# Attention and the second expert layer in one block of programs, the first routing cut to 22 vector operations, scores moved ahead of values and turns

## The chip, the cores and the metric

One Trainium2 chip, one NeuronCore of it. The time is device microseconds of one launch. The engines are PE (TensorE, with PEld for its weight loads), DVE (VectorE), ACT (ScalarE), POOL (GpSimd) and SP (SyncE, which only issues DMAs here). Each runs its own program in order and meets the others at semaphores.

## The reference, cut to what matters

Input x is 2 x 1024 tokens of 128 numbers. Four layers follow each other, each with a residual add: a gated linear recurrence, a grouped mixture of 16 experts, a recurrence with gelu over 1024 steps, and the layer of this case, `_L1_ffn_ref`:

```python
scores = jnp.einsum('bhsk,bhtk->bhst', Q[..., :KPH], K) / math.sqrt(KPH)   # 16 heads, KPH = 4
attn = jax.nn.softmax(scores, axis=-1)
ao = jnp.einsum('bhst,bhtv->bhsv', attn, V)
mla_out = ao @ o_w + o_b
probs = jax.nn.softmax(mla_out @ router_w + router_b, axis=-1)              # 8 experts
topw, topi = jax.lax.top_k(probs, TOPK)                                     # TOPK = 2
topw = topw / (topw.sum(-1, keepdims=True) + 1e-08)
h1 = gelu(einsum(mla_out, w1) + b1); h2 = einsum(h1, w2) + b2               # 128 -> 256 -> 128
return hs + 0.3 * sum over the two picked experts of topw * h2
```

## The kernel before, in words

`build` runs the layers one after the other; `attention_experts` holds the last one. It has two blocks of programs, `attention` and `gelu_experts`. All engines meet at the end of a block.

**The attention loop.** The work is cut into 256 units (8 groups of 4 heads, two query halves each, 16 units in a half), all engines walk over t = 0 to 279. At t, PE makes the `scores` of unit t (two matmuls into a pair of PSUM banks; there are two pairs, in turn), DVE takes `maximum(t)` of that pair, one reduction of 128 x 1024. 21 units later (LAG) PE makes the same scores turned round with the maximum subtracted (`weights`), ACT takes their exponent (two `exponent` a unit), and PE multiplies them by the values (`values`, in pieces). At the end of a half ACT copies the summed outputs from bank 7 (`take_outputs`); the first `values` of the next half waits for this copy (`ot_done`). Some units later PE turns the copied outputs (`turn_outputs`) into a bank pair, and DVE divides them (`outputs`, two instructions). Before the change, at such a unit PE turns first, then does `weights`, then `scores`; DVE does `outputs` and then `maximum`.

**Batch 0's routing, hidden in batch 1's attention.** The first batch of 1024 tokens has its attention by t = 155. From t = 156 PE makes its projections and (t = 168, LOGIT_AT) its router logits. DVE then does the routing between its maxima, by `steps_at`: softmax, all-pairs comparisons (`compare`, 15 instructions), counting, the place of each token in blocks of 128 sorted by expert (`place_step`; PE's prefix products at t = 182), then which expert each of the 23 blocks belongs to (k = 30 to 33, which ends in `of_done`), the biases of these blocks (34 to 38), and the weights (`weight_step`). That is 55 DVE instructions from t = 168 to 196. POOL sends the tokens to their places in DRAM (`moe_in`).

**SP's queue.** SP's program waits for `of_done`, loads the weights of the first six blocks, and only then loads the sorted tokens back:

```python
            sp.wait_ge(of_done, 1)
            for j in range(WRING):          # WRING = 6
                weights_in(j)               # reads the expert's number, then one DMA of 256 KB
            sp.wait_ge(sent, 16 * TOPK * TB)
            xin = moe_in.rearrange("(b p) d -> p b d", p=P)
            for q in range(QUADS):          # QUADS = 6
                end = min(4 * q + 4, BLOCKS)
                sp.dma_start(xb[:, 4 * q:end, :], xin[:, 4 * q:end, :]).then_inc(blocks_in, 16)
```

PE turns these tokens in `turn_blocks(q)` at t = 257, 260, 263, 268, 271 and 274 (BLOCKS_AT), after the last scores; each waits for all six loads (`pe.wait_ge(blocks_in, 16 * QUADS)`) and stands at the head of PE's work of that t.

**The sorted blocks.** After the loop PE runs 23 blocks through their experts (`up`, `down`, ACT's gelu in `hidden`), and among them makes batch 1's projections and logits; DVE routes batch 1 between `block_outputs`. Behind block 12 ACT takes the exponent of batch 1's probabilities (`probabilities(1)`), with a table load before and after it.

**The dense products.** The second block, `gelu_experts`, runs batch 1 through all 8 experts (16 dense units: `up` 2 matmuls of 512 columns, `down` 8 of 128), adds batch 0's gathered outputs, and stores.

Of the kernel before, what the change touches and what calls it, by code (L numbers as in the profile page):

```python
# [1034 lines left out]
def attention_experts(nc, own, a, m, ps, out):  # L1035
# [10 lines left out]
        "pr": sb("e_pr", [P, NT, E1]), "tot": sb("e_tot", [P, TB]), "beats": sb("e_beats", [P, TB, E1 * E1]),  # L1046
# [6 lines left out]
    with ExitStack() as inner:  # L1053
        attention(nc, inner, a, m, ps, e)
    gelu_experts(nc, own, a, m, ps, e, out)
# [5 lines left out]
STEPS_ALL = 17  # L1061
STEPS_PLACE = 38
STEPS_WEIGHT = 44
STEPS_FIRST = 46
# [4 lines left out]
EXP_AT = 171  # L1069
PLACE_AT = 182  # L1070
# [4 lines left out]
def steps_at(t):  # L1075

    if t == LOGIT_AT:
        return range(0, 1)
    if t == LOGIT_AT + 1:
        return range(1, 3)  # L1080
    if EXP_AT + 2 <= t < EXP_AT + 10:
        return range(3 + 2 * (t - EXP_AT - 2), 5 + 2 * (t - EXP_AT - 2))
    if t == PLACE_AT:
        return range(19, 20)
    if PLACE_AT < t <= PLACE_AT + 14:
        return range(20 + 2 * (t - PLACE_AT - 1), min(22 + 2 * (t - PLACE_AT - 1), STEPS_FIRST + 1))
    return range(0)


def route_step(nc, link, k, e, b, logits, done, free=None):  # L1090
# [3 lines left out]
    pr, tot, beats, rk, pick = e["pr"][:, tiles], e["tot"][:], e["beats"][:], e["rk"][:], e["pick"][:]  # L1094
    flat = lambda t: t.rearrange("p i e -> p (i e)")
    wide = tot.rearrange("p (i o) -> p i o", o=1).broadcast_to([P, TB, E1])
    if k == 0:
        ins = nc.vector.tensor_tensor(pr, logits.rearrange("p (i e) -> p i e", e=E1),
                                      e["rb"][:].rearrange("p (o e) -> p o e", o=1).broadcast_to([P, TB, E1]), ALU.add)
        if free is not None:  # L1100
            ins.then_inc(free, 1)
            link.eng.wait_ge(free, done["logits"])
        else:
            link(ins)
    elif k == 1:
        link(nc.vector.tensor_reduce(tot, pr, AX, ALU.max))
    elif k == 2:
        nc.vector.tensor_tensor(pr, pr, wide, ALU.subtract).then_inc(done["arg"], 1)
    elif k == 3:
        link.eng.wait_ge(done["ex"], b + 1)  # L1110
        link(nc.vector.tensor_reduce(tot, pr, AX, ALU.add))
    elif k == 4:
        link(nc.vector.reciprocal(tot, tot))
    elif k == 5:
        link(nc.vector.tensor_tensor(pr, pr, wide, ALU.mult))
    elif k < 14:
        link(compare(nc, pr, beats, E1, range(k - 6, k - 5)))
    elif k == 14:
        link(count(nc, rk, beats, E1))
    elif k == 15:  # L1120
# [84 lines left out]
def pair_uses():  # L1205

    units, turns, blocks, n = {}, {}, {}, 0
    for t in range(T_END + 3):
# [12 lines left out]
        if t < ALL_UNITS:  # L1221
            units[t] = n
            n += 1
# [961 lines left out]
```

## Time and profile before

| | us |
|---|---|
| three runs, median (lowest to highest) | 1351.73 (1350.53 to 1355.93) |
| profiled execution | 1350.67 |
| its span | 1348.9 |
| attention loop, first to last maximum | 883.87 to 1218.07 |
| rest of the loop, without scores | to 1244.2 |
| sorted blocks | 1244.2 to 1278.56 |
| dense products | 1279.36 to 1346.2 |

In the timelines a line is a run of like instructions: start, length, engine, line, count, and in brackets how long the engine was idle before them and who released it. A length of x8 maxima is from the start of the first to the end of the last.

### The profile page before, as it was taken

How to read it: one execution, taken by the hardware profiler on the slowest of the kernel's cores; microseconds unless marked ns; L12 is line 12 of the kernel's file. 1: busy time of each engine (PE TensorE's matmuls, PEld its weight loads, DVE VectorE, ACT ScalarE, POOL GpSimd, SP SyncE). 2: the span in 40 equal slices, each digit the busy share in tenths (PEclk: the TensorE clock that was granted, in tenths of full speed). 3: DMA queues.
4: the chain of work that ended last, by engine and by line, in shares of the span. 5: the costliest groups of instructions: out<-in, count | busy, mean ns of one | idle time of the engine just before them, and what ended most of it. 6: DMA issues, size and time to landing. Idle time of an engine off the chain costs nothing. (4 is left out here: it accounts for less than half of the span.)

```text
span 1348.9 us, 32532 instructions
## 1 busy us (share of the span) xinstructions
PE 1275.6 (95%) x12093; PEld 822.8 (61%) x12111; DVE 871.8 (65%) x2851; ACT 766.2 (57%) x3896; POOL 107.3 (8%) x162
## 2 busy tenths in 40 slices
PE   5798989999999999999999999999999997999898
PEld 3575658888788887888866666533322332233766
DVE  5896895555555554555544442599999979992224
ACT  3101215555555555555555555459998876988542
POOL 0361000000000000000000000050000001210040
PEclk9898989999999999999999999999999989999999
DMA  2001120001000000000000000110000001010621
GB/s 56 0 1 36 36 62 26 19 25 54 14 20 25 25 23 10 25 25 19 8 2 2 2 2 2 51 30 15 5 2 1 1 1 54 19 53 2 178 63 48
DMA packets 33695, 35.24 MB, mean 26 GB/s; under 512 B 5497, under 2 KB 28353, under 8 KB 33537
## 3 DMA queue, kind: packets, MB, share of 16 engines
q1 hardware_dynamic: 31680, 30.28, 7.7%
q0 software_dynamic: 1024, 2.10, 0.5%
q8 instruction: 95, 1.56, 0.5%
q10 hardware_dynamic: 832, 0.79, 0.2%
q14 instruction: 64, 0.52, 0.1%
HBM read 27.26 MB, written 5.11 MB: 24 GB/s over the span
## 5 line engine op out<-in xcount | busy, mean ns | idle before, releaser
L798 PE MATMUL banks<-c_fill,c_A 128*128 128x320 f16 (+1 forms) x1760 | 422.5, 282 | 0.0
L1008 DVE TENSOR_TENSOR c_h<-c_hall,c_h 128x2 f16<-128x2 f32 x1024 | 164.1, 160 | 321.5 <-ACT c_hall L773 321.5
L771 ACT ACTIVATE c_h<-banks 128x2 f16<-128x2 f32 x1024 | 176.4, 172 | 278.4 <-PE banks L845 274.0
L1855 DVE TENSOR_REDUCE d_mx<-banks 128x2 f32<-128x1024 f32 x256 | 298.5, 1216 | 15.9 <-PE banks L1643 13.2
L1437 ACT ACTIVATE d_ex<-banks 128x512 f32<-128x512 f32 x512 | 271.6, 603 | 36.4 <-PE banks L1670 31.8
L848 PE MATMUL banks<-c_h,c_A 128*128 128x2 f16 x1024 | 181.7, 177 | 0.0
L813 PE MATMUL banks<-xT,wt 128*128 128x128 f32 x768 | 179.1, 315 | 0.0
L840 PE MATMUL banks<-c_h,c_A 128*128 128x2 f16 x1024 | 178.6, 174 | 0.0
L773 ACT ACTIVATE c_hall<-banks 128x2 f32<-128x2 f32 x1024 | 177.2, 173 | 0.0
L1683 PE MATMUL banks<-d_ex,d_vs 128*32 128x256 f32 x2048 | 166.0, 397 | 9.3 <-ACT d_ot L1468 9.2
L775 ACT ACTIVATE c_hq<-banks 128x2 f16<-128x2 f32 x1023 | 171.2, 167 | 0.0
L845 PE MATMUL banks<-c_hq,c_A 128*128 128x2 f16 x1023 | 170.9, 167 | 0.0
L841 PE MATMUL banks<-c_h,c_A 128*128 128x2 f16 x1024 | 167.2, 163 | 0.0
L798 PEld LDWEIGHTS banks<-c_fill,c_A 128*128 128x128 f16 x1760 | 158.7, 102 | 0.0
L840 PEld LDWEIGHTS banks<-c_h,c_A 128*128 128x128 f16 x1024 | 97.9, 96 | 68.8 <-ACT c_h L771 51.6
L848 PEld LDWEIGHTS banks<-c_h,c_A 128*128 128x128 f16 x1024 | 97.9, 96 | 38.8
L813 PEld LDWEIGHTS banks<-xT,wt 128*128 128x128 f32 x768 | 119.3, 195 | 0.0
L1670 PE MATMUL banks<-d_qm,d_rows 32*128 32x512 bf16 x512 | 115.2, 387 | 0.4 <-ACT d_ex L1437 0.4
L845 PEld LDWEIGHTS banks<-c_hq,c_A 128*128 128x128 f16 x1023 | 97.6, 95 | 28.3
L1643 PE MATMUL banks<-d_rows 32*128 32x512 bf16 x512 | 100.5, 389 | 12.1 <-DVE d_mx L1855 9.0
L841 PEld LDWEIGHTS banks<-c_h,c_A 128*128 128x128 f16 x1024 | 100.7, 98 | 0.0
L1643 PEld LDWEIGHTS banks<-d_rows 32*128 32x128 bf16 x512 | 24.2, 91 | 116.6 <-DVE d_mx L1855 71.6
(299 smaller groups left out, 1686.8 us busy)
## 6 DMA issues: line engine op xcount, KB each, us to landing
wt<-in_moe SPq DMA_DIRECT2D x64, 192.0 KB, 2.4
r_wr<-in_moe SPq DMA_DIRECT2D x23, 256.0 KB, 2.9
e_wt<-in_moe SPq DMA_DIRECT2D x8, 256.0 KB, 2.6
d_rows<-d_part SPq DMA_DIRECT2D x96, 8.0 KB
moe_in<-ident SPq DMA_DIRECT2D x1, 1472.0 KB, 6.8
r_xb<-moe_in SPq DMA_DIRECT2D x5, 256.0 KB, 4.0
moe_out<-r_yb SPq DMA_DIRECT2D x5, 256.0 KB, 3.4
x<-in_x SPq DMA_DIRECT2D x4, 256.0 KB, 4.3
```

Source lines behind the costliest of these rows:

```text
L771: nc.scalar.activation(h1[:, s, :], guess(s), ACT.Gelu, scale=1.0 / ZSCALE).then_inc(h1_done, 1)
L773: nc.scalar.activation(hall[:, :, t], full(s), ACT.Gelu, scale=1.0 / ZSCALE).then_inc(hf_done, 1)
L775: nc.scalar.activation(hq[:, s, :], full(s), ACT.Gelu, scale=1.0 / ZSCALE).then_inc(hq_done, 1)
L798: nc.tensor.matmul(ps[6 - 2 * (s // HALF)][:, P:P + n], A12[:, 0, :], fill[:, 0:n], start=False, stop=True, skip_group_check=True)
L813: nc.tensor.matmul(ps[2 * bool(up) + i // 2][:, P * (i % 2):P * (i % 2) + P], wt[:, u % WR, int(bool(up)), :], xT[:, t:t + P], start=True, ...
L840: nc.tensor.matmul(z, A12[:, 1, :], h1[:, prev, :], start=False, stop=True, skip_group_check=True)
L841: nc.tensor.matmul(z, A12[:, 0, :], h1[:, prev, :], start=False, stop=True, skip_group_check=True)
L845: nc.tensor.matmul(guess(s), A12[:, 0, :], (hq if t else h1)[:, prev, :], start=False, stop=True, skip_group_check=True).then_inc(guess_ps, 1)
L848: nc.tensor.matmul(z, A12[:, 0, :], h2[:, prev, :], start=False, stop=True, skip_group_check=True).then_inc(z_ps, 1)
L1437: nc.scalar.activation(ex[:, op % NE, :], slot(EXPS[op])[:], ACT.Exp, scale=0.5).then_inc(slot_out, 1)
L1683: mm = nc.tensor.matmul(ps[7][32 * hh:32 * hh + 32, c:c + 256], vs[:, n % 2, tt, hh, :], ex[:, (HG * k + hh) % NE, c:c + 256], start=(tt = ...
L1855: nc.vector.tensor_reduce(mx[:, g % 2, kh, tile, 2 * heads:2 * heads + 2], banks[:, pair(use):pair(use) + 2, :], AX, ALU.max).then_inc(pai ...
```

## The change

1. `gelu_experts` is gone as a block of its own; its programs stand behind those of `attention` in the same block. Its tiles lie over ones that are free by then. PE's first dense product (`dense_up(0)`) stands after `down` of block 21, ahead of that of block 22.
2. Routing: the two best experts are found by the largest logit, a tie-break, masking and the largest again (`pick_step`, 12 operations), with no comparisons and without the softmax; one operation makes `hit`, nine the places: 22 in all, one at a t, from t = 168 to 193 (PICK_AT, HIT_AT, PLACED_AT). PE's prefix products are at t = 184.
3. What is left of the routing moves behind the last maximum: `block_experts` (six operations, ending in `of_done`) to t = 256, `block_biases` and the first of `weight_step` to t = 258, ACT's exponent from t = 171 to 262, the rest to t = 268. In the second batch the exponent's input (`arg`) is made after the 12 picks; ACT still takes it behind block 12.
4. In a unit PE makes the scores first in every case; the first `values` of a half is moved behind the scores of the next t (`values_late`); `turn_outputs` stands behind `weights`; DVE does `maximum` and then `outputs`.

SP's program is the same up to its end, where the dense stage's loads and stores are added. The core of the diff:

```diff
-EXP_AT = 171
-PLACE_AT = 182
+EXP_AT = 262
+PLACE_AT = 184
+PICK_AT = {t: k for k, t in enumerate((168, 169, 171, 172, 173, 174, 175, 176, 177, 178, 180, 181))}
+HIT_AT = 182
+PLACED_AT = {t: k for k, t in enumerate((184, 185, 187, 188, 189, 190, 191, 192, 193))}
 BLOCKS_AT = {257: 0, 260: 1, 263: 2, 268: 3, 271: 4, 274: 5}
...
+def values_late(unit):
+    return [(k, piece) for k, piece in values_at(unit) if k % TB == 0 and piece == 0]
...
+    elif k == 6:
+        link(nc.vector.scalar_tensor_tensor(out=rest, in0=e["pick"][:, 0], scalar=-3e38, in1=pr, op0=ALU.mult, op1=ALU.add))
+    elif k == 7:
+        link(nc.vector.tensor_reduce(best, rest, AX, ALU.max))
+    else:
+        second = k > 7
+        pick = e["pick"][:, 1 if second else 0]
+        part = k - 8 if second else k - 2
+        if part == 0:
+            link(nc.vector.tensor_tensor(pick, rest if second else pr, over(best if second else tot), ALU.is_equal))
+        elif part == 1:
+            link(nc.vector.tensor_tensor(pick, pick, desc.rearrange("p (o e) -> p o e", o=1).broadcast_to([P, TB, E1]), ALU.mult))
+        elif part == 2:
+            link(nc.vector.tensor_reduce(best, pick, AX, ALU.max))
+        else:
+            link(nc.vector.tensor_tensor(pick, pick, over(best), ALU.is_equal))
...
+            def block_experts():
+                step(nc.vector.tensor_tensor(square, first(nb[:], E1), upto, ALU.mult))
+                step(nc.vector.tensor_reduce(en[:], square, AX, ALU.add))
+                step(nc.vector.tensor_tensor(every, first(en[:], BLOCKS), last(number, E1), ALU.is_le))
+                step(nc.vector.tensor_reduce(of[:], every, AX, ALU.add))
+                step(nc.vector.tensor_scalar(of[:], of[:], float(E1 - 1), None, ALU.min))
+                nc.vector.tensor_copy(of_i[:], of[:]).then_inc(of_done, 1)
...
-                if turn_at(t) is not None:
-                    turn_outputs(turn_at(t))
-                elif t < ALL_UNITS:
+                if t < ALL_UNITS:
                     scores(t)
+                for k, piece in values_late(unit - 1):
+                    values(k, piece)
...
-                if turn_at(t) is not None and t < ALL_UNITS:
-                    scores(t)
+                if turn_at(t) is not None:
+                    turn_outputs(turn_at(t))
                 for k, piece in values_at(unit):
-                    values(k, piece)
+                    if (k, piece) not in values_late(unit):
+                        values(k, piece)
...
+                if j == BLOCKS - 2:
+                    dense_up(0)
...
+                if t == ALL_UNITS:
+                    block_experts()
+                if t == ALL_UNITS + 2:
+                    weight_step(nc, step, 0, e, 0, route)
+                    block_biases()
+                if t == EXP_AT + 6:
+                    for k in range(1, 11):
+                        weight_step(nc, step, k, e, 0, route)
+                    both_weights()
             outputs(HALVES - 1)
             block_outputs(0)
             block_outputs(1)
             ve.wait_ge(logit_ps, 1)
-            for k in range(3):
-                route_step(nc, step, k, e, 1, ps[1][:, 0:TB * E1], route)
+            pick_step(nc, step, 0, e, 1, desc, ps[1][:, 0:TB * E1], logits_read, 0)
+            pick_step(nc, step, 1, e, 1, desc)
+            for k in range(2, 6):
+                pick_step(nc, step, k, e, 1, desc)
             block_outputs(2)
-            for k in range(3, 10):
-                route_step(nc, step, k, e, 1, None, route)
+            for k in range(6, PICKS):
+                pick_step(nc, step, k, e, 1, desc)
+            weight_step(nc, step, 0, e, 1, route)
             block_outputs(3)
```

## Rows read from the trace of the kernel before

**Rows 1.** The page: busy time of the engines, and DVE's costliest group.

```profile
PE 1275.6 (95%) x12093; PEld 822.8 (61%) x12111; DVE 871.8 (65%) x2851; ACT 766.2 (57%) x3896; POOL 107.3 (8%) x162
...
L1855 DVE TENSOR_REDUCE d_mx<-banks 128x2 f32<-128x1024 f32 x256 | 298.5, 1216 | 15.9 <-PE banks L1643 13.2
```

**Rows 2.** Timeline of DVE over one half of 16 units, from maximum(65).

```profile
961.27 9.43 DVE L1855 TENSOR_REDUCE d_mx<-banks 128x2 f32<-128x1024 f32 x8
971.08 1.22 DVE L1855 TENSOR_REDUCE d_mx<-banks 128x2 f32<-128x1024 f32 x1 [0.39 <-PE banks L1643]
972.45 0.26 DVE L1868 RECIPROCAL d_rs<-banks 128x16 f32<-128x16 f32 x1
...
972.99 8.01 DVE L1855 TENSOR_REDUCE d_mx<-banks 128x2 f32<-128x1024 f32 x7
...
992.18 0.26 DVE L1868 RECIPROCAL d_rs<-banks 128x16 f32<-128x16 f32 x1
```

**Rows 3.** Timeline of PE and ACT at the end of that half.

```profile
969.31 0.62 ACT L1468 COPY d_ot<-banks 128x512 f32<-128x512 f32 x1
...
970.08 0.64 PE L1683 MATMUL banks<-d_ex,d_vs 128*32 128x256 f32 x8 [0.67 <-ACT d_ot L1468]
...
970.65 0.39 PE L1643 MATMUL banks<-d_rows 32*128 32x512 bf16 x2
...
971.75 0.65 PE L1693 MATMUL banks<-ident,d_ot 128*128 128x128 f32 x4
```

**Rows 4.** Windows, columns PE, PEld, DVE, ACT, POOL, clock, DMA: 29 units with routing, 29 without.

```profile
1102.61:1150.16 47.55, 36.16 (x369) 10.14 (x369) 44.85 (x86) 33.05 (x62) 8.82 (x17) 0.93 0.13 43
1154.26:1189.55 35.29, 33.01 (x360) 10.42 (x354) 34.08 (x34) 32.11 (x62) 12.42 (x21) 1.00 0.08 25
```

**Rows 5.** Timeline of DVE: two that lead to of_done, and a lone routing instruction.

```profile
1131.47 0.34 DVE L1936 TENSOR_TENSOR r_big<-r_en,r_con 128x184 f32<-128x184 f32 x1
...
1133.57 0.18 DVE L1942 CAST r_of_i<-r_of 128x23 int32<-128x23 f32 x1
...
1145.31 0.28 DVE L1894 TENSOR_REDUCE e_w<-r_big 128x16 f32<-128x128 f32 x1
```

**Rows 6.** Timeline of SP's issues, and the landing times of the sorted tokens.

```profile
1134.75 5.96 SPq L1374 DMA_DIRECT2D r_wr<-in_moe  x6
1187.61 3.23 SPq L1383 DMA_DIRECT2D r_xb<-moe_in  x6
...
DMA to landing us min/median/max: 2.9/4.2/5.6
```

**Rows 7.** Timeline where the scores end: PE's first turn_blocks, DVE's last maximum.

```profile
1217.91 0.66 PE L1740 MATMUL banks<-ident,r_xb 128*128 128x128 f32 x4
1218.11 0.17 DVE L1862 TENSOR_TENSOR d_mtop<-d_mx 128x16 f32<-128x16 f32 x1
```

**Rows 8.** Timeline of the sorted blocks around the second batch's exponent.

```profile
1259.14 0.22 DVE L1098 TENSOR_TENSOR e_pr<-banks,e_rb 128x64 f32<-128x64 f32 x1 [1.44 <-PE banks L1720]
...
1262.45 0.69 DVE L1961 COPY r_yb<-banks 128x512 f32<-128x512 f32 x1 [2.58 <-PE banks L1761]
1262.65 1.28 ACT L1454 ACT_TABLE_LOAD   x1
...
1263.94 0.26 ACT L1454 ACTIVATE e_pr<-e_pr 128x64 f32<-128x64 f32 x1
1264.22 1.28 ACT L1508 ACT_TABLE_LOAD   x1
```

**Rows 9.** Timeline and chain of waits where the second block begins.

```profile
1277.19 0.71 PE L1761 MATMUL banks<-r_wr,r_hb 128*128 128x128 f32 x4 [0.27 <-ACT r_hb L1461]
...
1279.39 5.37 PE banks L2067 x8
...
1286.55 1.72 PE banks L2067 x4
```

**Rows 10.** PE after a long wait: timeline, and windows with its clock.

```profile
40.21 0.64 PE L299 MATMUL banks<-ident,ksq 128*128 128x128 f32 x4 [4.26 <-ACT ksq L230]
...
40.21:44.00 3.79, 3.79 (x20) 3.79 (x21) 1.24 (x2) 1.17 (x2) 0.00 (x0) 0.56 0.00 0
```

More of the change, by code:

```diff
@@ L1053, in attention_experts @@
     with ExitStack() as inner:
-        attention(nc, inner, a, m, ps, e)
-    gelu_experts(nc, own, a, m, ps, e, out)
+        attention(nc, inner, a, m, ps, e, out)
 BLOCKS = (TOPK * T + E1 * (P - 1)) // P
@@ L1101, in route_step @@
             ins.then_inc(free, 1)
[L1102 removed]
+            link.eng.wait_ge(free, use + 1)
         else:
@@ L1261, in spread_at, with attention @@
     return t + 4 if t + 4 < len(SPREADS) else 0
-def attention(nc, own, a, m, ps, e):
+def attention(nc, own, a, m, ps, e, out):
     sb, sem = scoped(nc, own)
@@ L1508, in _ @@
                     nc.scalar.preload_act_table(ACT.Gelu)
+            for u in range(DENSE):
+                n, c = dense(u)
+                if u >= 2:
+                    act.wait_ge(y_ps, u - 1)
+                for h in range(2):
+                    act.wait_ge(h_ps, 2 * u + h + 1)
+                    nc.scalar.activation(act_[:, u % 2, h, :], ps[2 * (u % 2) + h][:], ACT.Gelu,
+                                         bias=b1[:, 2 * n + h:2 * n + h + 1]).then_inc(act_done, 1)
+                if 5 <= u < 5 + NC:
+                    q = u - 5
+                    act.wait_ge(cT_ps, q + 1)
+                    nc.scalar.copy(combT[:, CH * q:CH * q + CH], ps[6 + q % 2][0:E1, :]).then_inc(cT_done, 1)
         @block.gpsimd
@@ new lines, in dense_down @@
+            def dense_down(u):
+                n, c = dense(u)
+                pe.wait_ge(act_done, 2 * u + 2)
+                if u < 2:
+                    pe.wait_ge(hb_done, 2 * BLOCKS)
+                if u >= 2:
+                    pe.wait_ge(acc_done, u - 1)
+                for i in range(4):
+                    for h in range(2):
+                        mm = nc.tensor.matmul(ps[4 + u % 2][:, P * i:P * i + P], act_[:, u % 2, h, P * i:P * i + P],
+                                              wt[:, n % 2, 2 + h, :], start=(h == 0), stop=(h == 1))
+                mm.then_inc(y_ps, 1)
@@ L1819, in _ @@
                     logits(1, ps[1]).then_inc(logit_ps, 1)
+            for u in range(DENSE):
+                if u + 1 < DENSE:
+                    dense_up(u + 1)
+                if 4 <= u < 4 + NC:
+                    turn_shares(u - 4)
+                if u in (9, 10):
+                    b2_product(u - 9)
+                if u >= DENSE - HALF:
+                    b2_product(HALF + u - DENSE + HALF)
+                dense_down(u)
         @block.vector
@@ new lines, in block_biases @@
+            def block_biases():
+                step(nc.vector.tensor_tensor(one[:], first(name, BLOCKS), last(of[:], E1), ALU.is_equal))
+                for h in range(2):
+                    step(nc.vector.tensor_tensor(every, one[:], first(b1[:, h::2], BLOCKS), ALU.mult))
+                    ins = nc.vector.tensor_reduce(bb[:, h], every, AX, ALU.add)
+                    if h == 0:
+                        step(ins)
+                ins.then_inc(bias_done, 1)
+                ve.wait_ge(bias_done, 1)
@@ L2128, in _ @@
             for u in range(DENSE):
-                n, c = unit(u)
+                n, c = dense(u)
                 ve.wait_ge(y_ps, u + 1)
```

367 lines of the change are left out of this document (140 added, 227 removed).

## The prediction

> **What bounds the kernel now.** I read the page first. It says PE 95% busy and DVE 65% [rows 1], but PE runs filler products in the long recurrence before, so that share decides nothing here; the change touches only what lies behind 883 us, and there I went by timelines, stage by stage.
>
> In the attention loop DVE is the pace. One half is 16 maxima; from one reciprocal to the next it takes 992.18 - 972.45 = 19.73 us [rows 2]. A run of seven maxima takes 8.01 us and one takes 1.22, so the step of a maximum is (8.01 - 1.22) / 6 = 1.13 us, and 16 of them are 18.1. The other 1.6 us of a half is: the wait of 0.39 us before the maximum at 971.08 (with the overlap of neighbours that it breaks, 0.47), the two instructions of `outputs` with a short wait for PE's turn (from 971.08 to the maximum at 972.99 is 1.91, so 0.78 over the step), 0.29 behind POOL's maxima (the run of eight takes 9.43 where 1.22 + 7 x 1.13 = 9.14 would do), and 0.08 for the top. PE is close behind: 33.01 of 35.29 us, ACT 32.11 [rows 4]. The 0.39 has a cause that can be seen: ACT copies the outputs at 969.31, PE's values wait for it until 970.08, and the scores that DVE needs stand behind those values, at 970.65 [rows 3].
>
> Behind the last maximum PE alone sets the pace: it goes from `turn_blocks` at 1217.91 [rows 7] through 21 units, the sorted blocks and the dense products almost without a pause, and the chain of waits that ends last is PE from 1279.39 on [rows 9]. So whatever holds PE after 1217.91 is paid in full.
>
> **Part 1, scores ahead of values and turns.** In a half, today the steps around the turn are 1.60 (from the maximum before, which starts at 961.27 + 9.43 - 1.22 = 969.48 [rows 2], to 971.08), 1.91 and 1.14 us. After: the scores of the ninth unit go out as soon as their bank pair is free, at about 969.6, ahead of the waiting values, and are there when DVE wants them: 1.13. Then PE has to do two pieces of values and the weights before the next scores (values from 970.08, 0.57 each, weights 0.31: scores at 971.5, DVE can start at 971.93 instead of 971.74): 1.32. Then maximum, `outputs` in 0.5, and scores that can start only when that maximum has freed its pair: 1.70. Sum 4.15 against 4.65: 0.5 us a half. Turns with scores behind them are at t = 42, 58, ... 250, 14 of them: 14 x 0.5 = 7.0 us. Bounds: 0.2 a half if PE or ACT keeps DVE waiting elsewhere (3), 0.69 if the 0.19 doesn't appear (9.7).
>
> **Part 2, the routing between the maxima.** The 29 units from 1102.61 to 1150.16 take 47.55 us; the like 29 units without routing take 35.29 [rows 4]: 12.3 us for 52 routing instructions, their gaps and the stall at the prefix products. After, 19 remain in this stretch. One of them costs its own time and 0.04: a lone one of 0.28 widened its step by 0.32 [rows 5], and 64-element ones take 0.22 [rows 8]; 19 x 0.26 = 4.9, and 0.5 for the unit whose scores wait for the bank pair behind the prefix products: 5.4. Gain 12.3 - 5.4 = 6.9, say 6.8 with the exponent taken out of ACT here. The units 156 to 171 before it are held by PE's projections and logits, which stay: nothing. Bounds 4 (clock drops of PE as now, 0.93 over this stretch) and 9.
>
> **Part 3, `of_done` moved to t = 256.** What of the 33 other instructions goes behind the last maximum finds DVE idle. But SP's program has not changed, and it waits for `of_done` before it loads six expert weights and then the sorted tokens, for which PE's `turn_blocks(0)` at t = 257 waits. Today the tokens are issued at 1187.61 [rows 6] and used at 1217.91 [rows 7], 30 us later. After, counted from the same DVE moment:
> - `block_experts` begins at the end of the top, 1218.28 [rows 7], and is six instructions of 0.17 to 0.34 [rows 5], 1.46 in all with five gaps of 0.035: `of_done` at 1219.9.
> - SP's six weights: from the end of the cast, 1133.75 [rows 5], to the end of the last issue, 1134.75 + 5.96 = 1140.71 [rows 6]: 7.0 us, to 1226.9.
> - six token loads: the last is issued at 1190.24 and lands 5.6 later, 8.2 us after the first began [rows 6]: 1235.1, with the semaphore 1235.3.
>
> PE gets there at 1217.91, so it stands 17.4 us, and so does all behind it: the weights of 21 units (ACT has nothing then), the turns, DVE's copies, `block_biases` and `arg` at t = 258, ACT's exponent at 262. The work of the 21 units is not shortened by the wait. Bounds: 15 if the last tokens land like the median (4.2) in a freer queue, 20 if 1.5 MB of weights just ahead of them hold them up by another 2 to 3.
>
> **Part 4, the clock.** After a wait of 4.26 us PE ran at half rate: granted clock 0.56 over 40.21 to 44.00 [rows 10], that is mostly 1.2 GHz of the two levels. In the tail PE has hardly any slack, so about 4 us at half rate cost 2.0. Bounds 1 (ACT paces part of it) and 4 (twice as long).
>
> **Part 5, the sorted blocks.** The second batch's exponent waits for `arg`. DVE starts that routing at 1259.14, does six operations to 1260.7, the copy at 1262.45, six picks and the subtraction at 0.26 each: `arg` at 1264.9. Today ACT loads the table at 1262.65 and takes the exponent at 1263.94 [rows 8]. The load has no wait of its own, so it stays there; the exponent moves to 1264.95, the second load and the gelu behind it by 1.0 us, and PE, which waits for that gelu, by as much: +1.0. Bounds 0 and 1.3.
>
> The Trainium skill (ScalarE: Activation LUTs, section What ACT_TABLE_LOAD costs) puts a drain of about 1380 ns behind each table load of about 1283 ns. The trace has the 1.28 and begins the exponent 0.01 us behind it, so I go by the trace. By the page's figure the exponent could start only at 1265.3 in either kernel, the late `arg` would cost nothing, and my sum would be 1.0 lower.
>
> **Part 6, the seam.** Today the last `down` starts at 1277.19 and ends near 1277.9, the block ends, PE's dense products begin at 1279.39 and the first two units take 5.37 us [rows 9], where two at full rate take 2 x 1.72 = 3.44: the first `dense_down` at 1284.76. After, `dense_up(0)` (1.72) fills the wait before the last `down`: 1276.8 + 1.72 + 0.6 + 1.72 = 1280.9. Gain 3.8: 1.5 of seam, 1.9 of clock, 0.4 of a wait for ACT. Bounds 1.9 (the clock drops anyway) and 3.9. The gathers of batch 0 wait for the last store, as now, and are used 40 us later: nothing.
>
> **Sum.** -7.0 - 6.8 + 17.4 + 2.0 + 1.0 - 3.8 = +2.8. On the profiled execution's 1350.67 us (span 1348.9 and 1.8 around it) that is 1353.5, 0.1% over the median of the runs, 1351.73. What a measurement of this kernel can tell from no change is about 0.5%, 6.8 us: 1345.0 to 1358.5 is "the same". The bounds add up to 1344.1 and 1367.
>
> **The rivals.**
> - *The loop gives little.* PE was 94% busy in clean halves and ACT 91% [rows 4]; if they, not DVE, hold the half once its two stalls are gone, parts 1 and 2 give their lower bounds, 7 instead of 13.8: 1360.3, slower. For it: the nearness of the three. Against it: PE's waits that I can name fall too.
> - *No stall at 257*, the faster side. If the tokens were loaded before the weights, or landed within the time PE needs anyway, parts 3 and 4 are gone: 1353.5 - 19.4 = 1334. It decides from a wait under 10 us on (1345). Against it: SP's order is written out, and 7.0 us of issue alone are on the record. For it: only that I have misread which waits stand where.
> - *The loop gives more*: the 0.19 doesn't appear and routing gives 9: 1353.5 - 2.7 - 2.2 = 1348.6, with a short half-rate stretch and quick landings down to 1344.
> - *The change doesn't do what it says*: the maxima behind the prefix products and logits stall as today and the routing saves only DVE time that PE needed; this is inside the first rival.
>
> **Chances.** My sum 0.58 (same 0.54, slower 0.04); the loop gives little 0.18 (slower); no stall 0.12 (faster); the loop gives more 0.10 (same 0.06, faster 0.04); something worse, a longer queue of DMAs, 0.02 (slower). Together: faster 0.16, same 0.60, slower 0.24. The likeliest case's own range is 1349 to 1358. The range 1344 to 1361 leaves out the case of no stall and the upper end of the first rival.
>
> **What the profile after would show.** Part 1: a half of 19.2 us between reciprocals and no idle time before the ninth maximum. Part 2: single small DVE instructions between maxima and 29 units in about 39 to 41 us. Part 3: PE idle for about 17 us before the first turn of the sorted tokens, released by a DMA, with SP's weights and tokens issued back to back just before; without it I am wrong by more than the rest together. Part 4: clock below 1 for some 4 us behind it. Part 5: ACT idle about 1 us between table load and exponent. Part 6: no idle PE between last `down` and first dense product, and a first pair at 1.72 us each.

## The result and the profile after

| | before | changed |
|---|---|---|
| median of 20 runs each, us | 1350.67 (1343.34 to 1355.93) | 1354.02 (1346.33 to 1358.67) |
| ratio | | 1.0035, 95% interval 1.0019 to 1.0051 |
| profiled execution (span) | 1350.67 (1348.9) | 1353.23 (1351.4) |

The changed kernel is 0.2 to 0.5% slower: clear of noise by its interval, yet within the 0.5% that I called no change, and its median is 0.5 us from the 1353.5 that was predicted. The changed kernel run again at another time (experiment 8) gave 1.0016 (0.9991 to 1.0041). The near-standstill hides two large terms of opposite sign. By the start times of the same instructions in both traces:

| stretch | before | changed | |
|---|---|---|---|
| maxima of t = 0 to 155 | 188.93 | 185.31 | -3.6 |
| t = 155 to 172 (projections, logits, first picks) | 29.81 | 30.96 | +1.15 |
| t = 172 to 201 (the rest of batch 0's routing) | 47.55 | 38.97 | -8.6 |
| t = 201 to 255 | 66.70 | 65.50 | -1.2 |
| last maximum to the first `turn_blocks` | 1.05 | 18.48 | +17.4 |
| from there to the first `up` | 26.32 | 28.30 | +2.0 |
| first `up` to the first `dense_down` | 40.37 | 36.13 | -4.2 |
| first `dense_down` to the end | 64.26 | 64.27 | 0.0 |

The rows sum to +2.9; the loop began 0.35 earlier (883.52 against 883.87), which leaves the 2.6 us between the two profiled executions.

The page of the changed kernel, to be read against [rows 1]: busy times have hardly moved (PE +1.2 us, DVE -2.8), and the chain of what ended last, which was all PE and 5% of the span long in the kernel before, now goes back through the wait to SP, the load and DVE's maxima.

```profile
PE 1276.8 (94%) x12111; PEld 823.3 (61%) x12111; DVE 869.0 (64%) x2836; ACT 767.6 (57%) x3896; POOL 107.4 (8%) x162
...
PE 19%; DVE 12%; issue 2%; ACT 1%; POOL 1%; DMA 1%; SPq 1%; DVEq 0%; POOLq 0%; ACTq 0%
```

DVE over a half of the loop, timeline of the changed kernel (it answers to [rows 2]):

```profile
959.89 11.94 DVE L1960 TENSOR_REDUCE d_mx<-banks 128x2 f32<-128x1024 f32 x10
971.75 0.25 DVE L1973 RECIPROCAL d_rs<-banks 128x16 f32<-128x16 f32 x1
...
972.32 6.88 DVE L1960 TENSOR_REDUCE d_mx<-banks 128x2 f32<-128x1024 f32 x6
...
991.05 0.25 DVE L1973 RECIPROCAL d_rs<-banks 128x16 f32<-128x16 f32 x1
```

From reciprocal to reciprocal it is 991.05 - 971.75 = 19.30 us, where it was 19.73. (A reciprocal is the first of the two instructions of `outputs`, once a half.) The ten maxima ahead of the reciprocal now form one run: the 0.39 us of idle time is gone. PE shows why, in its timeline of the same half, to be read against [rows 3]: the scores of 968.26 stand ahead of the values, which no longer wait for ACT's copy, and `turn_outputs` at 970.71 follows the scores of 970.17.

```profile
968.26 0.39 PE L1688 MATMUL banks<-d_rows 32*128 32x512 bf16 x2 [0.22 <-DVE d_mx L1960]
968.71 0.64 PE L1728 MATMUL banks<-d_ex,d_vs 128*32 128x256 f32 x8
...
970.17 0.39 PE L1688 MATMUL banks<-d_rows 32*128 32x512 bf16 x2
...
970.71 0.66 PE L1738 MATMUL banks<-ident,d_ot 128*128 128x128 f32 x4
```

Four windows of the changed kernel (start, end and length, then the busy time of PE, PEld, DVE, ACT and POOL, PE's granted clock as a share of full speed, and the DMA share): 29 units with routing, 29 without (both against [rows 4]), then the first 5 us behind the stall and all that follows it up to the first `up`.

```profile
1099.79:1138.76 38.97, 34.65 (x369) 10.52 (x365) 37.73 (x53) 32.30 (x62) 7.99 (x16) 0.98 0.03 10
1142.96:1177.35 34.39, 33.64 (x360) 10.87 (x356) 33.93 (x34) 31.92 (x62) 12.43 (x21) 1.00 0.06 20
...
1222.73:1227.80 5.07, 5.07 (x29) 1.82 (x29) 2.47 (x7) 2.17 (x4) 0.00 (x0) 0.50 0.00 0
1222.73:1251.03 28.30, 27.54 (x256) 10.32 (x256) 8.85 (x26) 21.77 (x43) 0.00 (x0) 0.91 0.01 1
```

Routing now costs 38.97 - 34.39 = 4.58 us over its clean neighbour, where it cost 12.26. DVE's timeline shows a routing operation standing alone between two maxima: the step from 1122.35 to 1123.74 is 1.39 us, 0.26 over the 1.13 of a bare one.

```profile
1122.35 1.23 DVE L1960 TENSOR_REDUCE d_mx<-banks 128x2 f32<-128x1024 f32 x1
1123.49 0.21 DVE L2009 TENSOR_TENSOR r_big<-r_nb,r_con 128x64 f32<-128x64 f32 x1
1123.74 1.22 DVE L1960 TENSOR_REDUCE d_mx<-banks 128x2 f32<-128x1024 f32 x1
```

Then the stall, in the timeline of all engines (it answers to [rows 5 to 7]). DVE's cast of the list of experts ends at 1207.31; SP issues six weights, and behind them the tokens; PE's first turn of these stood still for 17.12 us, released by that load.

```profile
1207.13 0.18 DVE L2028 CAST r_of_i<-r_of 128x23 int32<-128x23 f32 x1
1208.32 5.92 SPq L1387 DMA_DIRECT2D r_wr<-in_moe  x6
1214.28 4.47 SPq L1396 DMA_DIRECT2D r_xb<-moe_in  x6
...
1222.73 1.11 PE L1785 MATMUL banks<-ident,r_xb 128*128 128x128 f32 x4 [17.12 <-DMA r_xb<-moe_in]
```

The timeline around the second batch's exponent, against [rows 8]. The table load runs at 1269.46 without waiting for anything; the exponent then waits 0.98 us for DVE's `arg` (L1115), and PE behind it idles 3.32 us.

```profile
1269.46 1.28 ACT L1478 ACT_TABLE_LOAD   x1
...
1271.46 0.23 DVE L1115 TENSOR_TENSOR e_pr<-e_pr,e_tot 128x64 f32<-128x64 f32 x1
1271.72 0.26 ACT L1478 ACTIVATE e_pr<-e_pr 128x64 f32<-128x64 f32 x1 [0.98 <-DVE e_pr L1115]
1272.00 1.28 ACT L1532 ACT_TABLE_LOAD   x1
...
1273.97 0.71 PE L1806 MATMUL banks<-r_wr,r_hb 128*128 128x128 f32 x4 [3.32 <-ACT r_hb L1485]
```

And the seam, in PE's timeline, against [rows 9]: the two first dense products (L1856) lie on both sides of the last `down`, take 1.72 us each from start to start, and PE doesn't idle between the last `up` (L1797) and the first `dense_down` (L1868): 4.84 us. In the kernel before it was 8.80, the two last lines here.

```profile
1282.32 0.68 PE L1797 MATMUL banks<-r_xbT,r_wr 128*128 128x128 f32 x4 [0.58 <-DMA r_wr<-in_moe]
1283.28 1.88 PE L1856 MATMUL banks<-d_mla,e_wt 128*128 128x512 f32 x4
1285.00 0.61 PE L1806 MATMUL banks<-r_wr,r_hb 128*128 128x128 f32 x4
1285.44 1.88 PE L1856 MATMUL banks<-d_mla,e_wt 128*128 128x512 f32 x4
1287.16 1.95 PE L1868 MATMUL banks<-e_wt,d_vs 128*128 128x128 f32 x16
...
1275.80 0.68 PE L1752 MATMUL banks<-r_xbT,r_wr 128*128 128x128 f32 x4 [0.82 <-DMA r_wr<-in_moe]
1284.60 1.95 PE L2077 MATMUL banks<-e_wt,e_act 128*128 128x128 f32 x16
```

### The profile page after: what moved, and what is told of

It is laid out like the page before. It is cut to its first block and busy times, and to the rows that moved or that the text cites. A ratio compares the mean times of both kernels' runs of the same rounds, so it can differ in the third digit from the quotient of the medians.

```text
span 1351.4 us, 32531 instructions
## 1 busy us (share of the span) xinstructions
PE 1276.8 (94%) x12111; PEld 823.3 (61%) x12111; DVE 869.0 (64%) x2836; ACT 767.6 (57%) x3896; POOL 107.4 (8%) x162
## 5 line engine op out<-in xcount | busy, mean ns | idle before, releaser
L845 PEld LDWEIGHTS banks<-c_hq,c_A 128*128 128x128 f16 x1023 | 97.5, 95 | 29.8
```

The lines of the kernel that those rows point to most:

```text
L845: nc.tensor.matmul(guess(s), A12[:, 0, :], (hq if t else h1)[:, prev, :], start=False, stop=True, skip_group_check=True).then_inc(guess_ps, 1)
```

## The experiments

"The stretch" below always means the time between starts of the same instructions as in the table above. Experiments 1 to 4 ran together (the kernel before had a median of 1346.37 us there), 5 to 8 together on the same chip at another time (1351.91), 9 and 10 on another chip (1349.5). Between these groups only stretches, spans and ratios are compared. A stretch comes from the one profiled execution of each kernel.

**1. The tokens loaded first.** SP's two steps change places; nothing else does.

```diff
-            sp.wait_ge(of_done, 1)
-            for j in range(WRING):
-                weights_in(j)
             sp.wait_ge(sent, 16 * TOPK * TB)
             xin = moe_in.rearrange("(b p) d -> p b d", p=P)
             for q in range(QUADS):
                 ...
+            sp.wait_ge(of_done, 1)
+            for j in range(WRING):
+                weights_in(j)
```

> The changed kernel with one edit in SP's program: the sorted tokens are loaded before the wait for of_done and the six expert weights, not behind them. Theory (the wait of 17.1 us before turn_blocks(0), and the clock behind it, are the whole cost of moving of_done to t = 256): about 19 us less than the changed kernel, 15.5 to 16.5 us less than the kernel before on the same chip, no idle PE before the first turn of the sorted tokens, and the stretch from there to the first sorted block back from 28.3 to 26.3 us. Rival (behind the tokens the weights are late as well, so that the wait only moves to the first up of the sorted blocks): weights are issued until about 1214 and land by 1217, up(0) comes at about 1232, so nothing is to be seen there; if the rival holds, the gain is under 12 us and PE waits for a DMA before the first up.

Measured: 1336.35 us (1332.33 to 1338.81), ratio 0.9917 (0.9886 to 0.9948), span 1333.3. SP's and PE's timelines of this kernel:

```profile
1175.67 3.28 SPq L1393 DMA_DIRECT2D r_xb<-moe_in  x6
1208.11 5.91 SPq L1387 DMA_DIRECT2D r_wr<-in_moe  x6
...
1205.33 0.66 PE L1785 MATMUL banks<-ident,r_xb 128*128 128x128 f32 x4
```

The tokens are issued 30 us ahead of their use and the last of them has landed at 1183.96, the stall is gone (last maximum to first turn 1.29 us instead of 18.48), and so is the half rate behind it (first turn to first `up` 26.31 instead of 28.30). Together 19.2 us; the span is 18.1 shorter, because PE ran at half rate behind the exponent here (below). Beside the kernel before, the span is 15.6 us shorter, as expected (15.5 to 16.5), but the medians differ by 10.0 us and the ratio means 7 to 15: the runs of the kernel before were low in this group (1346.37 against 1349.5 and more in the others), and why isn't known. The weights, now issued at 1208.11, are not missed at the first `up`, 1231.64. So the place of one wait in SP's queue, not the time of the six instructions, cost what the change had won.

**2. The list of experts made at t = 194 again.** The other way to take the same wait away: SP as in the changed kernel, `block_experts` back among the maxima.

```diff
-                if t == ALL_UNITS:
+                if t == 194:
                     block_experts()
```

> The changed kernel with block_experts at t = 194, behind the last place step, and SP's program as it is. Theory: the stall goes as well, since the tokens are then issued 70 us before they are used; the six instructions cost DVE 1.5 to 1.7 us in one unit among the maxima, so it is 17 to 18 us faster than the changed kernel and 1 to 2 us slower than the kernel with the tokens first. Rival (the cost at t = 257 is not of_done but the burst of small DVE work or something else of the tail): the stall stays.

Measured: 1337.56 us (1328.22 to 1339.16), ratio 0.9917 (0.9883 to 0.9951), span 1336.1. Its window over t = 172 to 201:

```profile
1100.41:1140.67 40.26, 33.30 (x369) 10.37 (x363) 39.02 (x58) 32.43 (x62) 8.86 (x17) 1.00 0.11 31
```

The stall and the half rate are gone as in experiment 1 (1.29 and 26.31 us), though the tokens still stand behind the weights in SP's queue: what mattered is when `of_done` comes, and the times of the two cures can't be told apart. (The tokens are issued at 1177.68, 30 us ahead of their use and not 70 as expected: they wait for POOL's sends as well.) The window is 1.3 us longer than the changed kernel's 38.97: this is all that the move had to gain.

**3. The seam's product back behind the last `down`**, on top of experiment 1.

```diff
-                if j == BLOCKS - 2:
-                    dense_up(0)
...
+            dense_up(0)
```

> The kernel with the tokens first, and dense_up(0) behind the last down of the sorted blocks instead of ahead of it. One block of programs still. Theory A (most of the 4.0 us gained at the seam is the end of the block, 1.5, and the clock that it lets drop, 1.9; the early product only fills a wait of about 0.5 us for ACT): 0.4 to 1.0 us slower than the kernel with the tokens first. Theory B (it is the early product that keeps PE busy enough): the clock drops in the first dense units, 2 to 3 us slower.

Measured: 1336.96 us (1333.55 to 1337.74), ratio 0.9916 (0.9886 to 0.9945), span 1335.8. PE's timeline here:

```profile
1266.19 0.68 PE L1797 MATMUL banks<-r_xbT,r_wr 128*128 128x128 f32 x4 [1.19 <-DMA r_wr<-in_moe]
...
1267.59 0.71 PE L1806 MATMUL banks<-r_wr,r_hb 128*128 128x128 f32 x4 [0.27 <-ACT r_hb L1485]
1268.14 3.60 PE L1856 MATMUL banks<-d_mla,e_wt 128*128 128x512 f32 x8
1271.57 1.95 PE L1868 MATMUL banks<-e_wt,d_vs 128*128 128x128 f32 x16
```

From the last `up` to the first `dense_down` it is 1271.57 - 1266.19 = 5.38 us against 4.84 in experiment 1 and 8.80 before. So of the seam only 0.54 us belongs to the early product; 3.42 come from having one block of programs: the pair of products follows the last `down` at once and takes 3.43 us at full rate where it took 5.21 (1279.39 to 1284.60 in the kernel before), and the 1.49 us of idle time ahead of it are gone. (From the 27th of ACT's 46 `hidden` instructions on, the difference to experiment 1 is 16.12 - 15.10 = 1.0 us, but 0.4 to 0.5 of that lies ahead of the seam: the last `up` waited 1.19 us for its weights here and 0.80 there.) The medians of 1 and 3 can't tell differences of this size.

**4. The order of a step undone** in the changed kernel: turns, scores, weights, values; `outputs` ahead of `maximum`.

```diff
-                if t < ALL_UNITS:
+                if turn_at(t) is not None:
+                    turn_outputs(turn_at(t))
+                elif t < ALL_UNITS:
                     scores(t)
-                for k, piece in values_late(unit - 1):
-                    values(k, piece)
...
-                if turn_at(t) is not None:
-                    turn_outputs(turn_at(t))
+                if turn_at(t) is not None and t < ALL_UNITS:
+                    scores(t)
                 for k, piece in values_at(unit):
-                    if (k, piece) not in values_late(unit):
-                        values(k, piece)
+                    values(k, piece)
...
+                if turn_at(t) is not None:
+                    outputs(turn_at(t))
                 if t in BLOCKS_AT:
                     blocks_turned(BLOCKS_AT[t])
...
-                if turn_at(t) is not None:
-                    outputs(turn_at(t))
```

> The changed kernel with part 4 of the change undone: turn ahead of weights and scores, the first values of a half in its own unit, outputs ahead of the maximum. Theory: a clean half goes back from 19.31 to 19.73 us, 11 clean halves and two or three in the routing, so 4.6 to 6 us slower than the changed kernel; and the idle DVE at t = 170 (1.32 and 1.04 us there in the changed kernel) shrinks by about 1 us, so 4 to 5 us net. Rival (the order is worth nothing outside the profiled places, PE and ACT take it back in the tail): under 2 us.

Measured: 1360.83 us (1356.98 to 1369.11), ratio 1.0098 (1.0064 to 1.0131), span 1367.2. The loop's maxima take 325.73 us against 320.74: +3.7 for t = 0 to 155, +1.3 for 201 to 255, +0.2 for 172 to 201, and -0.2 for 155 to 172, where the changed kernel had lost 1.15 to the kernel before. The order undone doesn't give that loss back here; experiment 10 comes back to it. Of the 15.8 us between the spans 2.7 more lie before the loop and 1.2 at the exponent (half rate for 3.4 us there); 6.6 are a surprise behind the stall. Its window from the first turn to the first `up`, and the first 24 us of it:

```profile
1230.67:1265.58 34.91, 34.24 (x255) 11.64 (x256) 8.85 (x26) 22.22 (x43) 0.00 (x0) 0.67 0.00 1
1230.67:1254.50 23.83, 23.24 (x140) 7.61 (x145) 4.62 (x12) 13.09 (x25) 0.00 (x0) 0.51 0.00 1
```

PE came out of a stall of 17.59 us at half rate and stayed there for 23 us, where it stayed for 5 in the changed kernel: 8.6 us over the kernel before instead of 2.0.

**5. The exponent two blocks later**, on top of experiment 1.

```diff
-                if j == 12:
+                if j == 14:
                     probabilities(1)
```

> As e1_tokens_first, with the exponent and normalizing of the second routing (probabilities(1)) put into the sorted blocks' stream at product 14 instead of 12, so that DVE's chain up to the exponent's argument has two blocks more. Theory: ScalarE's 0.98 us between the table load and the exponent is the wait for that argument; it is gone here, the stretch from the first up to the 27th hidden block goes from 22.26 to 21.3 us, the kernel is about 1.0 us faster than e1 (span 1332.3, ratio near 0.991). Rival: the weights of the routing, which follow the exponent on DVE, come later by two blocks and the downs or dense products wait for them, or ScalarE's later load of the table falls where a hidden block is wanted sooner: no gain, or slower by 0.5 to 1 us than e1.

Measured: 1334.22 us (1332.62 to 1336.45), ratio 0.9893 (0.9857 to 0.9929), span 1331.0. (Moving the exponent shifts the 27th hidden block ahead of it, so that the 22.26 of the expectation can't be compared; the sum from the first `up` to the first `dense_down` can: 35.23 against 37.36.) ACT's and PE's timelines of this kernel:

```profile
1251.85 1.28 ACT L1478 ACT_TABLE_LOAD   x1
1253.14 0.26 ACT L1478 ACTIVATE e_pr<-e_pr 128x64 f32<-128x64 f32 x1
...
1255.39 0.71 PE L1806 MATMUL banks<-r_wr,r_hb 128*128 128x128 f32 x4 [1.57 <-ACT r_hb L1485]
```

ACT's wait of 0.98 us is gone, and the exponent follows its table load within 0.01 us again. The gain is 2.1 and not 1.0, for PE, idle for 1.57 us instead of 3.32, didn't fall to half rate behind it. In experiment 1 it did:

```profile
1255.00:1258.40 3.40, 3.40 (x19) 3.40 (x18) 0.00 (x0) 1.19 (x5) 0.00 (x0) 0.53 0.48 107
```

**6. The first dense product in the wait for the tables**, on top of experiment 5.

```diff
-                if j == BLOCKS - 2:
+                if j == 14:
                     dense_up(0)
```

> As e5_exponent_behind_14, with the first dense product (dense_up(0)) moved from ahead of the last blocks to product 14, behind the exponent on the queues. Theory: TensorE idles 2.4 us there for the blocks that ScalarE doesn't activate during its two table loads and the exponent; the dense product of 1.7 us fills that, so that only the 0.46 us that it hid at its old place comes back: 1.2 us faster than e5, and TensorE's idle there falls to under 1 us. Its granted clock may stay full there, which would be worth another 1.2 us. Rival: TensorE's stream is in order and ScalarE is the bound there: the product delays the next ups, hidden blocks come later by as much, and the time is that of e5 or up to 1.7 us more.

Measured: 1332.37 us (1331.04 to 1332.95), ratio 0.9876 (0.984 to 0.9911); 1.85 us under experiment 5 on the same chip. From the first `up` to the first `dense_down` it takes 33.56 us against 35.23, so 1.7 of the product's 1.72 came back; the spans agree at 1331.0 and 1331.1, because the loop began 1.7 us later in this execution. PE's timeline:

```profile
1254.77 1.88 PE L1856 MATMUL banks<-d_mla,e_wt 128*128 128x512 f32 x4
1257.12 0.71 PE L1806 MATMUL banks<-r_wr,r_hb 128*128 128x128 f32 x4 [0.47 <-ACT r_hb L1485]
```

This is the best of the study: 1.2% under the kernel before.

**7. Filler in the stall.** The changed kernel with idle products ahead of the first `turn_blocks`.

```diff
+                if t == ALL_UNITS + 1:
+                    take_pair(TURNED[0])
+                    for _ in range(64):
+                        idle_product(ps[pair(TURNED[0])])
                 if t in BLOCKS_AT:
                     turn_blocks(BLOCKS_AT[t])
```

> The changed kernel, with 64 idle products of 512 columns (about 0.215 us each, 13.8 us in all; they compute nothing that is used) ahead of the turns of the first sorted block, where TensorE stands for 17.1 us. It leaves nothing out. Theory: the stall is the wait for the tokens' rows, so its length stays (first turn 17 to 18.5 us behind the last maximum), but TensorE doesn't come out of it at half rate: from the first turn to the first up 26.3 us as in the kernel before instead of 28.3 (changed kernel) and 34.9 (order undone), 2 us or more faster than the changed kernel, and less spread between executions. Rival: the half rate behind the stall is not a matter of TensorE's idleness (it comes with the burst of transfers and of the turns): the stretch stays 28 us or more, and the time is the changed kernel's or longer.

Measured: 1354.60 us (1346.97 to 1358.52), ratio 1.0025 (0.9999 to 1.0052), span 1355.9. The stall has its length (18.38 us), and the stretch behind it is 29.09 us: my theory, in the form in which I gave it, fell. PE's first turn in its timeline:

```profile
1224.69 0.66 PE L1785 MATMUL banks<-ident,r_xb 128*128 128x128 f32 x4 [3.09 <-DMA r_xb<-moe_in]
```

and windows on what follows it:

```profile
1224.69:1226.50 1.81, 1.81 (x16) 0.86 (x16) 1.08 (x3) 0.80 (x2) 0.00 (x0) 0.94 0.00 0
1226.50:1233.30 6.80, 6.80 (x41) 2.13 (x39) 2.08 (x5) 4.02 (x8) 0.00 (x0) 0.51 0.01 2
```

The four turns take 0.66 us, full rate, and the half rate begins about 1.6 us behind their start and lasts 6.8. Either the 3.09 us still idle were enough, or PE's idleness isn't the cause. Experiment 9 asks this.

**8. The changed kernel again**, beside 5 to 7.

> The changed kernel as it is, once more, on the same chip as e5 to e7. Theory: ratio to before near 1.0035; the stretch from the first turn to the first up differs between executions by the time that TensorE is granted half rate behind the stall (5 us in the profiled execution of the changed kernel, 24 us in that of e4). Rival: the 24 us belong to the order undone alone; here it is again 28.3 us.

Measured: 1353.52 us (1346.95 to 1355.61), ratio 1.0016 (0.9991 to 1.0041), span 1353.8. Its window behind the stall:

```profile
1224.47:1252.68 28.21, 27.12 (x256) 10.31 (x257) 8.86 (x26) 21.77 (x43) 0.00 (x0) 0.91 0.00 1
```

The rival's figure: 28.2 us as in the first profiled execution. Two executions of this kernel agree at 28.2 to 28.3. Whether the 34.9 of experiment 4 belongs to its order or to chance, one profile of each can't tell; experiment 4's other runs lie between 1356.98 and 1365.78, most of them below its profiled one (1369.11).

**9. The stall filled to the end.** As experiment 7, with 78 products for 64.

> As e7_filler_in_the_stall with 78 idle products instead of 64 (16.8 us at 0.215 us each), so that nearly nothing is left of the 3.1 us that TensorE idled there behind the filler. It leaves nothing out. Theory: what put TensorE at half rate 2 us behind the turn in e7 was the 3.1 us that were left idle; with under 1 us left the stretch from the first turn to the first up is the 26.3 us of the kernel before (29.1 in e7, 28.3 in the changed kernel), and the time about 2 us less than the changed kernel's. Rival: the half rate comes with what runs behind the stall, whatever TensorE did before; the stretch stays at 28 us or more.

Measured: 1354.24 us (1345.50 to 1355.73), ratio 1.0035 (1.0022 to 1.0048), span 1343.7. Windows from the first turn to the first `up`, and on the wait before it, from the last maximum on:

```profile
1215.43:1241.75 26.32, 25.56 (x256) 9.87 (x257) 8.85 (x26) 21.66 (x43) 0.00 (x0) 1.00 0.00 1
1197.00:1215.43 18.43, 18.31 (x96) 7.87 (x88) 2.85 (x9) 1.83 (x4) 1.22 (x5) 1.00 0.58 168
```

With PE busy for 18.31 of 18.43 us of the wait the clock stays at 1.00 and the stretch is 26.32 us, as in the kernel before. That speaks for the idle time as the cause, and so do the profiles of experiments 1, 2, 3, 5, 6 and 10: no stall, and 26.31 to 26.33 us in each. It doesn't settle it: this execution had a high clock everywhere (mean 0.993, and 1.00 from 100 to 200 us, where the changed kernel's had 0.93), so the full clock here may be of that execution. The timed runs don't show the 2 us either: 1.0035 stands beside the changed kernel's 1.0035 and 1.0016, though with intervals of 0.0013 to 0.0025 to either side, 2 to 3 us, they could hardly have. The profiled execution was the lowest of its eight, and most of its shortness, 6 to 8 us, lies before the loop even begins (first maximum at 877.44 against 883.52 and 885.34). What holds the seven others up isn't known.

**10. Experiment 1 with the order undone**, which prices the order without the stall. Edit: those of experiments 1 and 4 together.

> e1_tokens_first (SP loads the tokens ahead of its wait for the list of experts, so no stall) with the order of one step as in the kernel before: turns, then scores, then weights, then values. It prices the order alone, without the stall's uncertain clock. Theory: half a block of the loop is 19.7 us instead of 19.3 and its programs up to the last maximum take 5 us more (325.7 against 320.7 as in e4 against the changed kernel), the rest as in e1: span 1338.3, ratio to before 0.995. Rival: in e4 the order also lengthened what lies behind the loop (34.9 against 28.3 us from the first turn to the first up); here too that stretch is over 27 us, and the span 1340 or more.

Measured: 1339.88 us (1338.68 to 1340.95), ratio 0.9924 (0.9910 to 0.9938), span 1339.1. Windows of t = 0 to 155, 201 to 255, the stretch with projections and logits (155 to 172), and that from the first turn to the first `up`:

```profile
887.52:1076.49 188.97, 181.20 (x1780) 56.63 (x1779) 183.09 (x180) 162.26 (x306) 23.14 (x61) 1.00 0.02 6
1143.39:1210.18 66.79, 64.06 (x689) 20.30 (x687) 64.48 (x65) 60.23 (x116) 14.02 (x28) 1.00 0.12 35
...
1076.49:1104.30 27.81, 27.81 (x259) 10.66 (x253) 21.48 (x24) 22.31 (x44) 1.39 (x6) 1.00 0.01 1
1211.23:1237.56 26.33, 25.57 (x261) 9.87 (x257) 10.54 (x34) 22.20 (x45) 1.22 (x5) 1.00 0.21 61
```

188.97 and 66.79 against 185.35 and 65.53 in experiment 1: the order is worth 3.6 and 1.3 us there, and 0.3 in t = 172 to 201, 5.2 in all. My total of 325.7 us for the loop came out at 322.7, and missed at one place: t = 155 to 172 took 27.81 us with the clock at 1.00, against 30.77 at 0.85 in experiment 4, which has the same order. The kernel before had 29.81 at 0.89, the changed one 30.96 at 0.86:

```profile
1068.83:1099.79 30.96, 30.87 (x253) 10.96 (x256) 21.67 (x23) 21.97 (x43) 1.39 (x6) 0.86 0.00 1
```

In the eleven other profiles of this study the stretch lies between 29.8 and 31.0 us with a clock between 0.85 and 0.90; only here, at 1.00, is it shorter. So with one order up to 3 us in this place come and go with the granted clock. In the changed kernel PE was busy without a pause when the clock fell there; at 1089.03 it had begun batch 0's router logits, 16 products of 8 columns, and the half rate came at 1091.3. All nine profiles of the new order have it, so what that order costs here at the full clock isn't known; two things show in the starts of the maxima. The step behind t = 156 takes 1.52 us in each of the nine and 1.28 in each of the three of the old order, at full clock: 0.24 us are the order's. And at the same clock of 0.89 experiments 1 and 2 still take 30.74 where the kernel before takes 29.81. The rival's long stretch behind the loop didn't come (26.33 us): the 34.9 of experiment 4 need the stall.

## Why the prediction was right, point by point

**Part 1, the order, -7.0.** Right in mechanism, about 2 us too large. The half went from 19.73 to 19.30 us where I had 19.2. The three steps around the turn were expected at 1.13, 1.32 and 1.70 and came at 1.13, 1.36 and 1.71. And the order undone costs 5.0 us in experiment 4 and 5.2 in experiment 10 (without t = 155 to 172), not 14 halves at the full price: the twelve clean turns give 0.45 each, but the one at t = 186 costs 0.15 (its two steps take 3.09 us in experiment 1 and 2.94 in experiment 10), and the one at t = 170 gives nothing, as said under experiment 10.

**Part 2, the routing, -6.8.** Right in mechanism, 1 to 1.5 us too small. The 29 units fell by 8.58 us, of which experiments 4 and 10 give 0.2 to 0.3 to the order, so the routing has 8.3; against the clean neighbours (35.29 to 34.39) it is 12.26 - 4.58 = 7.7. Both come by difference: no experiment undid the routing alone. I had 5.4 us left over for the 19 instructions, and 4.58 was measured: 19 times the 0.26 of a lone instruction is 4.9, and the 0.5 us for the wait behind the prefix products can't be seen in the sum. The clock is in it as well: in these units it was 0.93 before and is 0.98 now.

**The loop together.** -13.8 predicted, -12.25 measured (332.99 to 320.74). The 1.15 us of t = 155 to 172, where I had "nothing", stand beside the 2 us too much in part 1 and the 1.5 too little in part 2. 0.24 of them are the order's. For the other 0.9 the cause stays open: the granted clock was 0.86 instead of 0.89, and experiment 10 shows that the clock alone can make as much there, but experiments 1 and 2 have them at 0.89 too.

**Part 3, the stall, +17.4.** Measured 18.48 - 1.05 = +17.4, with 17.12 us idle on PE. The terms: `of_done` 1.8 us behind the last maximum's end, 6.9 us from the cast's end to the end of the six weight issues (7.0 predicted), 8.45 from the first token issue to the turn (8.2 to 8.4). Experiments 1 and 2, which undo it from either end, show that it is why the change gained nothing.

**Part 4, the clock, +2.0.** Measured +1.98 and +1.89 in two executions; 5.07 us at 0.50 in the first (the windows above). The size came from [rows 10], a place with a wait of 4.26 us, and that it fitted so well is in part luck: one execution of a kernel with the same stall paid 8.6. My upper bound of 4 was too low.

**Part 5, the exponent, +1.0.** Measured +0.97, with 0.98 us of wait on ACT. Undoing it (experiment 5) gave 2.1, since PE's pause had half rate behind it in experiment 1, which it is compared with; in the changed kernel's first profile it had not. The Trainium skill (ScalarE: Activation LUTs, section What ACT_TABLE_LOAD costs) has a drain of about 1380 ns behind a table load. The traces don't agree: in the kernel before and in experiment 5 the exponent begins 0.01 us behind the load's 1.28, and in the changed kernel the late `arg` is paid in full, where the drain would have hidden it.

**Part 6, the seam, -3.8.** From the last `up` to the first `dense_down` it went from 8.80 to 4.84: -3.96. I gave 1.5 to the seam, 1.9 to the clock and 0.4 to ACT's wait. Experiment 3 bears the split out: 3.42 from the single block (1.49 of it idle time, 1.78 clock), 0.54 from the early product. (I took the pair's length of 5.37 for its time from start to start, 5.21; the first `dense_down` of the kernel before starts at 1284.60.) The whole stretch from the first `up` on changed by +0.97 (part 5), -3.96 (this) and a further -1.26: the kernel before ran at half rate for 3.4 us behind the exponent, and the changed kernel's first profile did not. That is not the change's: the changed kernel's second profile (experiment 8) has the half rate there, and so have experiments 1 to 4, 7, 9 and 10, with the same exponent.

**The rivals.** "No stall at 257" was priced at 1334, 16.7 us under the kernel before; the span of experiment 1 is 15.6 under it, its median 10.0. It was wrong of the changed kernel and, by the spans, nearly right as a price. "The loop gives little" fell: PE was busy for 33.64 of 34.39 us in the clean window and still let DVE go faster. "The loop gives more" fell too: it gave 1.5 us less than my sum, not 4.9 more.

The sum came to +2.8 against a measured +2.6 in the profiles and +3.4 in the medians. The mechanisms were right, but that the sum fits to 0.2 us is luck: the order gave 1.9 less than forecast and t = 155 to 172 lost 1.15, while the routing gave 1.5 more, the clock behind the exponent 1.26, the seam 0.2, and the loop began 0.35 earlier.

## What to carry to other kernels

When an instruction that signals is moved, follow its semaphore to the queue that waits for it, and list what stands behind that wait: here six small vector operations, worth 1.3 us among the maxima, held up a load that had nothing to do with them and cost 19. A queue should hold its loads in the order in which their conditions come true, not in that of the program's steps. And where ACT changes tables, give the matrix engine a product that doesn't need ACT: here 1.67 of its 1.72 us came back.

## What the runs showed of the hardware that was not expected

- The time at half rate behind a pause is no fixed price. Behind 17 us of idle PE it was 5 us in one kernel (in both its profiles) and 23 in another; behind 3.1 us (experiment 7) it came 1.6 us late and lasted 6.8; behind 3.3 us at the exponent it lasted 3.4 us in experiment 1 and in the changed kernel's second profile, and in its first it didn't come.
- The clock also fell where PE had not idled: in the changed kernel PE was busy for 30.87 of the 30.96 us of t = 155 to 172, and the clock fell at 1091.3, behind the router logits. The same place shows it in eleven of the twelve profiles; what spared experiment 10 isn't known.
- The burst of transfers alone doesn't bring it: with PE busy through the wait, and the same loads under way (DMA share 0.58), the clock stayed at 1.00 in the one profile of experiment 9. Whether the idle time alone brings it stays open, since the timed runs showed no gain.
- The spread of one kernel's runs goes with the granted clock. The 22 runs of the kernel before beside experiments 5 to 8 go from 1341.73 us at a mean clock of 0.991 to 1356.16 at 0.978. Experiment 6 spread over 1.9 us only, at 0.987 to 0.990; why it is so even was not tried. Across kernels the clock doesn't order the times: beside experiment 9 (0.986 to 0.993, median 1354.24) the kernel before had a lower clock (0.981 to 0.987) and the shorter time (1349.5).
- In this kernel ACT's table load doesn't wait for the semaphore of the operation that it serves: it ran at 1269.46, and the exponent waited behind it until 1271.72.
